# Low part of h by GpSimd from a scaled copy of ScalarE, the square in the other product bank, and a new order on VectorE

## Chip, cores and metric

One core of one Trainium2 chip. The metric is the device time of one execution in microseconds; lower is better.

## The reference

Two scans over 64 time steps, on 64 rows of batch and 512 features, everything in float32. A GRU cell runs over x; its hidden state is added to x. The result drives 64 Runge-Kutta steps of a coupled oscillator, whose q is added again. Both scans start from `cond`.

```python
# GRU cell, per time step
gi = x @ W_ih + b_ih;  gh = h @ W_hh + b_hh
r = sigmoid(i_r + h_r);  z = sigmoid(i_z + h_z)
n = tanh(i_n + r * h_n);  h = (1 - z) * n + z * h
# oscillator, four derivative evaluations (stages) per time step
dq = q - q**3 / 3 - p + drive + tanh(q) @ coupling.T + bias
dp = EPSILON * (q + ALPHA - BETA * p)
```

## The kernel before

All state lies with the features on the 128 partitions, as tiles of 128 x 256 (four blocks of 64 batch rows). Each float32 product is made of three float16 products: a value is scaled by a power of two, rounded to a high part (`h_hi`, `th_hi`, `xs_hi`), and the rest is the low part (`h_lo`, `th_lo`, `xs_lo`); high by low weight, high by high, low by high are summed.

The order on every engine is written out by hand, one instruction list per engine, and semaphores connect them. Time step t (0 to 63) has four stages s. In each, VectorE makes `q` (`stage_q`), ScalarE its tanh `th`, `th_hi` and the square `sq`, VectorE makes `th_lo` (`split_tanh_lo`), the cube term (`stage_cube`), the term y = q - b (`stage_y`) and the seed of the next stage's sums (`seed_e`), and TensorE adds `coupling(t, s)`, 48 matmuls, onto that seed in one of two PSUM banks, `ps_rk[s % 2]`. `th` and `sq` share the PSUM bank `ps_act`, `y_b` and `part` the bank `ps_own`.

Between those products TensorE is filled with independent work. After stages 0 and 1 come 18 matmuls each of `project`, the input projections gi of later chunks of four time steps (steps 1 to 58 only). After stages 2 and 3 come the products of the GRU cell of step t + 2 (`gates_rz`, `gates_n`). The cell of step t + 1 meanwhile runs on ScalarE (`gate_rz`, `gate_n`, `gate_z`, `split_h_hi`), VectorE (`cell_n_rh`, `cell_n_in`, `split_h_lo`) and GpSimd (`cell_d` to `cell_drive`). `start_e` puts the cell's result into the seed of the next step.

x is scaled per chunk of four steps. VectorE takes the largest of each x (`size_x`, until step 49), TensorE sums these over the partitions in four matmuls of one column (`sum_x_sizes`), and `scale_x` makes the power of two in four small operations. This happens in the chunk steps t = 0, 2, 6, ..., 50. ScalarE splits one x in steps 3 to 54 and two in steps 1 and 2 (`xs_hi` and a scaled copy `xs_scaled`, of which GpSimd makes `xs_lo`).

Of the kernel before, what the change touches and what calls it, by code (L numbers as in the profile page):

```python
# [5 lines left out]
P = 128  # L6
# [36 lines left out]
def gru_rk4_kernel(nc, x_in, cond_in, wih_in, whh_in, cpl_in, bih_in, bhh_in, bias_in, out):  # L43
# [15 lines left out]
    with ctx:  # L59
# [6 lines left out]
        def sem(name):  # L66
            return ctx.enter_context(nc.semaphore(name))
# [81 lines left out]
        ps_own = bank("ps_own")  # L149
        th, sq = ps_act[:, 0:KB], ps_act[:, KB:2 * KB]  # L150
        y_b, part = ps_own[:, 0:KB], ps_own[:, KB:2 * KB]

        size_sums = ps_rk[1][:, 300:300 + T // CHUNK + 1]

# [184 lines left out]
        def _(pe):  # L339
# [16 lines left out]
            def coupling(t, s):  # L356
                if s == 0:
                    pe.wait_ge(e1_seeded, t + 1)
                else:
                    pe.wait_ge(e_seeded, 3 * t + s)  # L360
                    if s == 1 and sizes_chunk(t) is not None:
                        c = sizes_chunk(t)
                        sum_x_sizes(c, size_sums[:, c:c + 1])
                pe.wait_ge(th_hi_ready, 4 * t + s + 1)
                product(ps_rk[s % 2], K, cpl_hi, cpl_lo, 0, th_hi, th_lo, rk_summed,
                        before_lo=lambda: pe.wait_ge(th_lo_ready, 4 * t + s + 1))

# [11 lines left out]

            def sum_over_partitions(sums, sizes, count):  # L380
                for i in range(count):
                    mm = nc.tensor.matmul(sums, ones[:, :], sizes[:, i:i + 1], start=False, stop=(i == count - 1),
                                          skip_group_check=True)
                mm.then_inc(size_summed, 1)

            def sum_x_sizes(c, sums):
                pe.wait_ge(x_size_ready, CHUNK * (c + 1))
                sum_over_partitions(sums, x_sizes[:, CHUNK * c:CHUNK * (c + 1)], CHUNK)

# [28 lines left out]
            pe.wait_ge(ones_ready, 3)  # L418
            sum_x_sizes(0, size_sums[:, 0:1])
            wih_sum = size_sums[:, T // CHUNK:T // CHUNK + 1]  # L420
            for k in range(K):
# [61 lines left out]
            second_round(10)  # L483
            sum_x_sizes(1, ps_own[:, 0:1])
            pe.wait_ge(gi_ready, 6)
# [63 lines left out]
        def _(act):  # L549
# [89 lines left out]
            def square(t, s):  # L639

                nc.scalar.activation(sq, q[:, s, :], ACT.Square,  # L641
                                     scale=(STAGE_DT[s] / 3) ** 0.5).then_inc(sq_ready, 1)
# [58 lines left out]
            def step(t):  # L701
# [31 lines left out]
                if more_cells:  # L733
                    split_h_hi(t + 1)
                for u in splits_x(t):
                    split_x_hi(u)
# [20 lines left out]
        def _(dve):  # L757
# [35 lines left out]
            def split_tanh_lo(t, s):  # L793

                dve.wait_ge(th_hi_ready, 4 * t + s + 1)
                dve.wait_ge(sq_ready, 4 * t + s + 1)
                fma(th_lo[:, :], th, TANH_SCALE, th_hi[:, :], th_lo_ready, ALU.subtract)

            def stage_cube(t, s):

                dve.wait_ge(sq_ready, 4 * t + s + 1)
                if s == 1:

                    dve.wait_ge(n_in_ready, min(t + 2, T))
                nc.vector.scalar_tensor_tensor(out=cube[:, :] if s == 0 else part, in0=sq, scalar=-OWN[s], in1=q[:, s, :],  # L805
                                               op0=ALU.add, op1=ALU.mult).then_inc(cube_ready, 1)


            def size_x(u):
# [6 lines left out]
                largest(x_sizes[:, u:u + 1], src, x_size_ready)  # L816

            def scale_x(c, i):
                power = x_pow2[:, c:c + 1]
                sums = ps_own[:, 0:1] if c == 1 else size_sums[:, c:c + 1]  # L820
                if i == 0:
                    dve.wait_ge(size_summed, sums_of(c))
                    nc.vector.tensor_scalar(power, sums, 2.0 ** -60, 2.0 ** -14, op0=ALU.max,
                                            op1=ALU.mult).then_inc(x_scaling, 1)
# [36 lines left out]
            nc.vector.memset(size_sums, 0.0).then_inc(ones_ready, 1)  # L861
            nc.vector.memset(ps_own[:, 0:1], 0.0).then_inc(ones_ready, 1)
            nc.vector.memset(half[:, :], 0.5).then_inc(half_ready, 1)
# [29 lines left out]
            def store_first(g):  # L893
# [16 lines left out]
            dve.wait_ge(size_summed, 2)  # L910
            nc.vector.tensor_scalar(wih_pow2[:, :], size_sums[:, T // CHUNK:T // CHUNK + 1], 2.0 ** -60, 2.0 ** -14, op0=ALU.max,
                                    op1=ALU.mult).then_inc(wih_scaling, 1)
# [175 lines left out]
            def step(t):  # L1088
                more_cells = t + 1 < T
                if t > 0:  # L1090
                    stage_y(t, 0)
                seed_e(t, 1)
                if more_cells:
                    sum_b(t, 0)
                if t > 0:
                    split_tanh_lo(t, 0)
                    stage_cube(t, 0)
# [21 lines left out]
                stage_base(t, 1)  # L1119
                stage_b(t, 1)  # L1120
                stage_q(t, 1)

                c = sizes_chunk(t)
                stage_y(t, 2)
                if c is not None:

                    scale_x(c, 0)
# [8 lines left out]
                if c is not None:  # L1136
                    scale_x(c, 2)
                if more_cells:
                    split_h_lo(t + 1)
                stage_q(t, 2)  # L1140

                end_q_sum(t)
                if more_cells:
                    end_b(t)
                if c is not None:
                    scale_x(c, 3)
                if t + SIZES_AHEAD < T:
# [17 lines left out]
        def _(pool):  # L1165
# [53 lines left out]
            def step(t):  # L1219
# [5 lines left out]
                if more_cells:  # L1225
# [45 lines left out]
```

## Time and profile before

| | |
|---|---|
| median of 3 runs | 939.99 us (939.63 to 940.57) |
| the profiled execution | 939.98 us, its span 938.2 us |
| TensorE clock granted | 1.00 of full speed in the steady part |
| TensorE / VectorE / ScalarE / GpSimd busy | 96% / 94% / 73% / 39% |
| one steady time step | 13.73 us |

The span is what the profiler records from the first to the last instruction; 1.8 us of the execution lie around it. In timelines the first number is the start, the second the duration. Operations of one engine overlap: VectorE's operations of 0.42 us start 0.33 us apart when nothing holds them. Durations end when the result is written.

### The profile page before, as it was taken

How to read it: one execution, taken by the hardware profiler on the slowest of the kernel's cores; microseconds unless marked ns; L12 is line 12 of the kernel's file. 1: busy time of each engine (PE TensorE's matmuls, PEld its weight loads, DVE VectorE, ACT ScalarE, POOL GpSimd, SP SyncE). 2: the span in 40 equal slices, each digit the busy share in tenths (PEclk: the TensorE clock that was granted, in tenths of full speed). 3: DMA queues.
4: the chain of work that ended last, by engine and by line, in shares of the span. 5: the costliest groups of instructions: out<-in, count | busy, mean ns of one | idle time of the engine just before them, and what ended most of it. 6: DMA issues, size and time to landing. Idle time of an engine off the chain costs nothing.

```text
span 938.2 us, 55624 instructions
## 1 busy us (share of the span) xinstructions
PE 905.3 (96%) x23959; PEld 863.2 (92%) x23959; DVE 884.7 (94%) x2372; ACT 681.1 (73%) x1669; POOL 363.1 (39%) x504
## 2 busy tenths in 40 slices
PE   5899999999999999999999999999999999999787
PEld 2689999999999999999999999999999999999774
DVE  7989999999999999999999999999999999999997
ACT  4958777777777777777777777777777777766653
POOL 0014444434434444443443444344344444433331
PEclk9999999999999999999999999999999999999999
DMA  9201111111011011101101110111000000000000
GB/s 341 75 25 32 43 32 33 31 37 33 26 38 32 28 37 32 37 26 38 32 26 37 32 35 29 37 32 31 21 21 26 27 15 26 27 20 20 26 15 14
DMA packets 29333, 35.83 MB, mean 38 GB/s; under 512 B 3616, under 2 KB 27936, under 8 KB 28960
## 3 DMA queue, kind: packets, MB, share of 16 engines
q1 hardware_dynamic: 29088, 32.27, 10.6%
q8 instruction: 189, 3.10, 1.4%
q14 instruction: 56, 0.46, 0.2%
HBM read 23.87 MB, written 8.39 MB: 34 GB/s over the span
## 4 chain that ended last, share of the span: by engine, by line
PE 88%; DVE 7%; issue 2%; ACT 2%; DMA 1%; SPq 0%; DVEq 0%; ACTq 0%
PE ps_rk L350 36%; PE ps_gi L404 25%; PE ps_rz L350 18%; PE ps_n L350 9%; DVE wih_lo L759 1%; DMA gi<-wih_in 1%; DVE q L759 1%; PE ps_gi L413 1%; DVE ps_own L805 1%; ACT ps_act L633 0%; ACT th_hi L637 0%; DVE ps_own L762 0%; DVE whh_lo L759 0%; DVE ps_own L759 0%; ACT gi L576 0%
## 5 line engine op out<-in xcount | busy, mean ns | idle before, releaser
L633 ACT ACTIVATE ps_act<-q 128x256 f32<-128x256 f32 x256 | 98.9, 386 | 157.4 <-DVE q L759 156.1
L404 PE MATMUL ps_gi<-xs_hi,wih_hi 128*128 128x256 f16 x720 | 196.3, 273 | 0.3 <-ACT gi L576 0.3
L404 PE MATMUL ps_gi<-xs_hi,wih_lo 128*128 128x256 f16 x720 | 196.2, 273 | 0.0
L404 PE MATMUL ps_gi<-xs_lo,wih_hi 128*128 128x256 f16 x720 | 196.2, 273 | 0.0
L350 PE MATMUL ps_rk<-th_hi,cpl_lo 128*128 128x64 f16 x4096 | 161.3, 193 | 13.7 <-ACT th_hi L637 12.8
L350 PEld LDWEIGHTS ps_rk<-th_hi,cpl_lo 128*128 128x128 f16 x4096 | 144.0, 98 | 20.2 <-issue 16.7
L350 PE MATMUL ps_rk<-th_lo,cpl_hi 128*128 128x64 f16 x4096 | 161.4, 193 | 0.0
L350 PE MATMUL ps_rk<-th_hi,cpl_hi 128*128 128x64 f16 x4096 | 161.4, 193 | 0.0
L350 PEld LDWEIGHTS ps_rk<-th_hi,cpl_hi 128*128 128x128 f16 x4096 | 137.1, 98 | 0.0
L350 PEld LDWEIGHTS ps_rk<-th_lo,cpl_hi 128*128 128x128 f16 x4096 | 137.1, 98 | 0.0
L759 DVE SCALAR_TENSOR_TENSOR th_lo<-ps_act,th_hi 128x256 f16<-128x256 f32 x256 | 108.1, 422 | 23.3 <-ACT ps_act L641 22.9
L1169 POOL TENSOR_TENSOR ring<-ring,q 128x256 f32<-128x256 f32 x63 | 46.1, 731 | 206.2 <-DVE ps_own L762 206.2
L637 ACT ACTIVATE th_hi<-ps_act 128x256 f16<-128x256 f32 x256 | 98.3, 384 | 8.2
L1172 POOL TENSOR_TENSOR q_step<-q 128x256 f32<-128x256 f32 x64 | 46.8, 731 | 147.8 <-DVE q L759 147.8
L576 ACT ACTIVATE gi<-ps_gi,gi_bias,gi_unscale 128x256 f32<-128x256 f32 x184 | 101.5, 553 | 2.8 <-PE ps_gi L404 1.6
L759 DVE SCALAR_TENSOR_TENSOR ps_rk<-ps_own,minus_y,e 128x256 f32<-128x256 f32 x192 | 94.7, 493 | 6.3
L641 ACT ACTIVATE ps_act<-q 128x256 f32<-128x256 f32 x256 | 97.9, 382 | 0.0
L1169 POOL TENSOR_TENSOR drive<-ring,rk_bias 128x256 f32<-128x256 f32 x63 | 38.7, 614 | 111.0 <-DVE h_lo L759 111.0
L805 DVE SCALAR_TENSOR_TENSOR ps_own<-ps_act,q 128x256 f32<-128x256 f32 x192 | 81.1, 422 | 0.1
L350 PE MATMUL ps_rz<-h_lo,whh_hi 128*128 128x64 f16 x2016 | 79.3, 193 | 0.0
L404 PEld LDWEIGHTS ps_gi<-xs_hi,wih_lo 128*128 128x128 f16 x720 | 70.4, 98 | 8.2
L404 PEld LDWEIGHTS ps_gi<-xs_hi,wih_hi 128*128 128x128 f16 x720 | 70.5, 98 | 7.3 <-ACT gi L576 0.4
(175 smaller groups left out, 2070.5 us busy)
## 6 DMA issues: line engine op xcount, KB each, us to landing
ring<-x_in SPq DMA_DIRECT2D x64, 128.0 KB, 2.3
out<-ring SPq DMA_DIRECT2D x64, 128.0 KB, 1.9
xs_raw<-x_in SPq DMA_DIRECT2D x60, 128.0 KB, 2.2
gi<-wih_in SPq DMA_DIRECT2D x4, 768.0 KB, 8.3
whh_raw<-whh_in SPq DMA_DIRECT2D x4, 768.0 KB, 11.5
cpl_raw<-cpl_in SPq DMA_DIRECT2D x1, 1024.0 KB, 15.6
q<-cond_in SPq DMA_DIRECT2D x1, 128.0 KB, 2.1
h<-cond_in SPq DMA_DIRECT2D x1, 128.0 KB, 8.6
```

Of the source, the lines that this page charges most:

```text
L350: mm = nc.tensor.matmul(ps[:, m * B:(m + 1) * B], w[:, k, w_cols + m * P:w_cols + (m + 1) * P], v[:, k * B:(k + 1) * B], start=False, stop ...
L404: last = nc.tensor.matmul(ps.rearrange("p (j b) -> p j b", j=CHUNK), w[:, k, m * P:(m + 1) * P], v[:, :, k, :], start=(r == 0), stop=(r == ...
L413: nc.tensor.matmul(ps, operand[:, 0:P], operand, start=True, stop=True)
L576: nc.scalar.activation(gi[g // M3 % 2][:, m, :, :].rearrange("p j b -> p (j b)"), piece_place(g), ACT.Identity, bias=gi_bias[:, m:m + 1], ...
L633: nc.scalar.activation(th, q[:, s, :], ACT.Tanh).then_inc(th_ready, 1)
L637: nc.scalar.activation(th_hi[:, :], th, ACT.Copy, scale=TANH_SCALE).then_inc(th_hi_ready, 1)
L641: nc.scalar.activation(sq, q[:, s, :], ACT.Square, scale=(STAGE_DT[s] / 3) ** 0.5).then_inc(sq_ready, 1)
L759: nc.vector.scalar_tensor_tensor(out=dst, in0=a, scalar=c, in1=b, op0=ALU.mult, op1=op1).then_inc(done, 1)
L805: nc.vector.scalar_tensor_tensor(out=cube[:, :] if s == 0 else part, in0=sq, scalar=-OWN[s], in1=q[:, s, :], op0=ALU.add, op1=ALU.mult).th ...
L1169: nc.gpsimd.tensor_tensor(dst, a, b, ALU.add).then_inc(done, 1)
L1172: nc.gpsimd.tensor_tensor(dst, a, b, ALU.subtract).then_inc(done, 1)
```

## The change

Five edits. (1) `split_h_lo` moves from VectorE to GpSimd, which subtracts `h_hi` from `h_scaled`, a float32 copy that ScalarE writes behind `h_hi` (`scale_h`). (2) The square goes to the upper half of the bank that the next stage's product uses, and in stages 0 to 2 ScalarE waits with it until VectorE has written that stage's seed into the same bank. (3) `split_tanh_lo` no longer waits for the square, which lies in another bank than `th` now. (4) VectorE's order: `split_tanh_lo` comes before `sum_b` in stage 0, and directly after `end_q_sum` in stage 3. (5) The sizes are summed by one matmul of four columns, ahead of the third part of `coupling(t, 1)`, into `ps_act`, and VectorE takes the largest of the four sums (`bound_x`) between `stage_b` and `stage_q` of stage 1.

```diff
+        def sq_place(t, s):
+            return ps_act[:, KB:2 * KB] if t == 0 and s == 0 else ps_rk[(s + 1) % 2][:, KB:2 * KB]
...
-            def sum_over_partitions(sums, sizes, count):
...
+                nc.tensor.matmul(sums_place(c), ones[:, :], x_sizes[:, CHUNK * c:CHUNK * (c + 1)], start=(c > 1), stop=True,
+                                 skip_group_check=True).then_inc(size_summed, 1)
...
+            def scale_h(u):
+                act.wait_ge(h_lo_ready, u + 1)
+                nc.scalar.activation(h_scaled[:, :], h[:, :], ACT.Copy, scale=scale[:, MAG_COND:MAG_COND + 1]).then_inc(h_scaled_ready, 1)
...
             def square(t, s):
-                nc.scalar.activation(sq, q[:, s, :], ACT.Square,
+                if s < 3 and (t, s) != (0, 0):
+                    act.wait_ge(e_seeded, 3 * t + s + 1)
+                nc.scalar.activation(sq_place(t, s), q[:, s, :], ACT.Square,
...
             def split_tanh_lo(t, s):
                 dve.wait_ge(th_hi_ready, 4 * t + s + 1)
-                dve.wait_ge(sq_ready, 4 * t + s + 1)
+                if (t, s) == (0, 0):
+                    dve.wait_ge(sq_ready, 1)
...
+            def bound_x(c):
+                dve.wait_ge(size_summed, sums_of(c))
+                nc.vector.tensor_reduce(x_bound[:, c:c + 1], sums_place(c), AX.X, ALU.max).then_inc(x_bound_ready, 1)
...
+            def split_h_lo(u):
+                pool.wait_ge(h_scaled_ready, u)
+                pool.wait_ge(h_hi_ready, u + 2)
+                subtract(h_lo[:, :], h_scaled[:, :], h_hi[:, :], h_lo_ready)
```

On VectorE, the program around stage 3 of a time step without chunk work, from the base of stage 2 to q_raw; before:

```order
L762 TENSOR_TENSOR base<-q,ps_own 128x256 [waits cube_ready]
L759 SCALAR_TENSOR_TENSOR h_lo<-h,scale,h_hi 128x256 [waits h_hi_ready]
L759 SCALAR_TENSOR_TENSOR q<-ps_rk0,rk_unscale,base 128x256 [waits base_ready,rk_summed]
L759 SCALAR_TENSOR_TENSOR q_sum<-q,q_step 128x256 [waits q_ready,q_step_ready]
L759 SCALAR_TENSOR_TENSOR b_raw<-q,ps_own 128x256 [waits q_ready,b_sum_ready]
L844 TENSOR_REDUCE x_sizes<-xs_raw 128x1 [waits xs_loaded1]
L759 SCALAR_TENSOR_TENSOR th_lo<-ps_act,th_hi 128x256 [waits sq_ready,th_hi_ready]
L805 SCALAR_TENSOR_TENSOR ps_own<-ps_act,q 128x256 [waits sq_ready]
L1063 TENSOR_SCALAR b_state<-b_raw 128x256 [waits b_raw_ready]
L759 SCALAR_TENSOR_TENSOR base<-q_sum,ps_own 128x256 [waits q_sum_ready,cube_ready]
L759 SCALAR_TENSOR_TENSOR e1_raw<-b_state,drive 128x256 [waits b_ready,drive_ready]
L759 SCALAR_TENSOR_TENSOR q_raw<-ps_rk1,rk_unscale,base 128x256 [waits base_ready,rk_summed]
```

and after the change, on the same engine at the same place:

```order
L779 TENSOR_TENSOR base<-q,ps_own 128x256 [waits cube_ready]
L776 SCALAR_TENSOR_TENSOR q<-ps_rk0,rk_unscale,base 128x256 [waits base_ready,rk_summed]
L776 SCALAR_TENSOR_TENSOR q_sum<-q,q_step 128x256 [waits q_ready,q_step_ready]
L776 SCALAR_TENSOR_TENSOR th_lo<-ps_act,th_hi 128x256 [waits th_hi_ready]
L776 SCALAR_TENSOR_TENSOR b_raw<-q,ps_own 128x256 [waits q_ready,b_sum_ready]
L823 SCALAR_TENSOR_TENSOR ps_own<-ps_rk0,q 128x256 [waits sq_ready]
L865 TENSOR_REDUCE x_sizes<-xs_raw 128x1 [waits xs_loaded1]
L1086 TENSOR_SCALAR b_state<-b_raw 128x256 [waits b_raw_ready]
L776 SCALAR_TENSOR_TENSOR base<-q_sum,ps_own 128x256 [waits q_sum_ready,cube_ready]
L776 SCALAR_TENSOR_TENSOR e1_raw<-b_state,drive 128x256 [waits b_ready,drive_ready]
L776 SCALAR_TENSOR_TENSOR q_raw<-ps_rk1,rk_unscale,base 128x256 [waits base_ready,rk_summed]
```

The row of h_lo is gone, th_lo has moved two rows up, to directly behind q_sum, and the cube (`ps_own<-...,q`) reads the square from `ps_rk0`.

On ScalarE, stage 2 of a time step, from the tanh to the second part of the x split (`ps_act<-q` and `ps_rk1<-q` behind th_hi are the square); before:

```order
L633 ACTIVATE ps_act<-q 128x256 [waits q_ready]
L637 ACTIVATE th_hi<-ps_act 128x256 [waits th_ready]
L641 ACTIVATE ps_act<-q 128x256
L602 ACTIVATE h_hi<-h,scale 128x256 [waits h_ready]
L562 ACTIVATE xs_hi1<-xs_raw,x_scale 128x256 [waits gi_summed,x_scaling,xs_loaded9]
L568 ACTIVATE xs_scaled<-xs_raw,x_scale 128x256 [waits xs_lo_ready]
```

and after the change:

```order
L647 ACTIVATE ps_act<-q 128x256 [waits q_ready]
L651 ACTIVATE th_hi<-ps_act 128x256 [waits th_ready]
L657 ACTIVATE ps_rk1<-q 128x256 [waits e_seeded]
L612 ACTIVATE h_hi<-h,scale 128x256 [waits h_ready]
L616 ACTIVATE h_scaled<-h,scale 128x256 [waits h_lo_ready]
L572 ACTIVATE xs_hi1<-xs_raw,x_scale 128x256 [waits gi_summed,x_scaling,xs_loaded9]
L578 ACTIVATE xs_scaled<-xs_raw,x_scale 128x256 [waits xs_lo_ready]
```

The square has a wait for `e_seeded` in front of it, and a fifth operation, `h_scaled`, stands between `h_hi` and the x split.

On GpSimd, the cell's last operations of a time step after the change, from the new h to the split of x:

```order
L1193 TENSOR_TENSOR h<-z_part,n_gate 128x256 [waits h_lo_ready,z_part_ready]
L1193 TENSOR_TENSOR ring<-ring,h 128x256 [waits h_ready,x_loaded3]
L1196 TENSOR_TENSOR h_lo<-h_scaled,h_hi 128x256 [waits h_hi_ready,h_scaled_ready]
L1193 TENSOR_TENSOR drive<-ring,rk_bias 128x256 [waits x1_ready]
L1196 TENSOR_TENSOR xs_lo1<-xs_scaled,xs_hi1 128x256 [waits xs_scaled_ready,xs_hi_ready]
```

Before, the row of h_lo was not there, and drive waited for `h_lo_ready`.

## Rows read from the trace of the kernel before

**Rows 1.** The page's first part: busy time, share of the span, instructions.

```profile
PE 905.3 (96%) x23959; PEld 863.2 (92%) x23959; DVE 884.7 (94%) x2372; ACT 681.1 (73%) x1669; POOL 363.1 (39%) x504
```

**Rows 2.** The chain of waits, steady part: start, us, what.

```profile
112.61 1.40 PE ps_rk L350 x48
...
126.34 1.40 PE ps_rk L350 x48
...
143.56 0.08 PE ps_rk L382 x4
```

**Rows 3.** Timeline of VectorE in one steady time step.

```profile
400.40 0.30 DVE L1006 TENSOR_SCALAR q<-q_raw 128x256 f32<-128x256 f32 x1
...
403.39 0.48 DVE L759 SCALAR_TENSOR_TENSOR q<-ps_rk,rk_unscale,cube 128x256 f32<-128x256 f32 x1
...
404.18 0.42 DVE L762 TENSOR_TENSOR ps_own<-q,ps_own 128x256 f32<-128x256 f32 x1
404.63 0.49 DVE L759 SCALAR_TENSOR_TENSOR ps_rk<-ps_own,minus_y,e 128x256 f32<-128x256 f32 x1
...
405.44 0.42 DVE L805 SCALAR_TENSOR_TENSOR ps_own<-ps_act,q 128x256 f32<-128x256 f32 x1
...
406.76 0.47 DVE L759 SCALAR_TENSOR_TENSOR q<-ps_rk,rk_unscale,base 128x256 f32<-128x256 f32 x1
...
409.80 0.48 DVE L759 SCALAR_TENSOR_TENSOR h_lo<-h,scale,h_hi 128x256 f16<-128x256 f32 x1
410.19 0.48 DVE L759 SCALAR_TENSOR_TENSOR q<-ps_rk,rk_unscale,base 128x256 f32<-128x256 f32 x1
...
411.89 0.42 DVE L759 SCALAR_TENSOR_TENSOR th_lo<-ps_act,th_hi 128x256 f16<-128x256 f32 x1
...
413.62 0.48 DVE L759 SCALAR_TENSOR_TENSOR q_raw<-ps_rk,rk_unscale,base 128x256 f32<-128x256 f32 x1
```

**Rows 4.** Timeline of ScalarE in the same step: gate_rz, and the square of stage 3.

```profile
401.74 0.68 ACT L598 ACTIVATE rz<-ps_rz,half_unscale 128x512 f32<-128x512 f32 x1
...
411.41 0.38 ACT L641 ACTIVATE ps_act<-q 128x256 f32<-128x256 f32 x1
```

**Rows 5.** Timeline of ScalarE in step 1, from stage 2's square to stage 3's.

```profile
77.32 0.38 ACT L641 ACTIVATE ps_act<-q 128x256 f32<-128x256 f32 x1
77.62 0.50 ACT L602 ACTIVATE h_hi<-h,scale 128x256 f16<-128x256 f32 x1
...
79.62 0.55 ACT L576 ACTIVATE gi<-ps_gi,gi_bias,gi_unscale 128x256 f32<-128x256 f32 x1
80.07 0.37 ACT L633 ACTIVATE ps_act<-q 128x256 f32<-128x256 f32 x1
80.48 0.38 ACT L637 ACTIVATE th_hi<-ps_act 128x256 f16<-128x256 f32 x1
80.76 0.38 ACT L641 ACTIVATE ps_act<-q 128x256 f32<-128x256 f32 x1
```

**Rows 6.** Timeline of a step without projections, q1 to next q1; last brackets: idle before.

```profile
871.09 0.48 DVE L759 SCALAR_TENSOR_TENSOR q<-ps_rk,rk_unscale,cube 128x256 f32<-128x256 f32 x1
...
872.02 0.39 ACT L637 ACTIVATE th_hi<-ps_act 128x256 f16<-128x256 f32 x1
...
872.55 0.63 PE L350 MATMUL ps_rk<-th_hi,cpl_lo 128*128 128x64 f16 x16 [1.51 <-ACT th_hi L637]
...
884.58 0.48 DVE L759 SCALAR_TENSOR_TENSOR q<-ps_rk,rk_unscale,cube 128x256 f32<-128x256 f32 x1
```

**Rows 7.** Timeline of GpSimd and TensorE around h_lo, in the step of rows 3.

```profile
410.36 0.61 POOL L1169 TENSOR_TENSOR drive<-ring,rk_bias 128x256 f32<-128x256 f32 x1 [1.68 <-DVE h_lo L759]
...
410.93 0.85 POOL L1172 TENSOR_TENSOR xs_lo<-xs_scaled,xs_hi 128x256 f16<-128x256 f32 x1
...
411.78 0.40 PE L350 MATMUL ps_rz<-h_lo,whh_hi 128*128 128x64 f16 x8
```

**Rows 8.** Timeline of VectorE in a chunk step: the first scale operation.

```profile
421.44 0.15 DVE L823 TENSOR_SCALAR x_pow<-ps_rk 128x1 f32<-128x1 f32 x1
```

More of the change, by code:

```diff
@@ L88, in gru_rk4_kernel @@
         x_sizes = sb("x_sizes", [P, T], BF16)
+        x_bound = sb("x_bound", [P, T // CHUNK])
         x_pow2 = sb("x_pow2", [P, T // CHUNK])
@@ L131, in gru_rk4_kernel @@
         h_lo = sb("h_lo", [P, KB], F16)
+        h_scaled = sb("h_scaled", [P, KB])
         rz = sb("rz", [P, 2 * KB])
@@ L149, in gru_rk4_kernel @@
         ps_own = bank("ps_own")
-        th, sq = ps_act[:, 0:KB], ps_act[:, KB:2 * KB]
+        th = ps_act[:, 0:KB]
         y_b, part = ps_own[:, 0:KB], ps_own[:, KB:2 * KB]
-        size_sums = ps_rk[1][:, 300:300 + T // CHUNK + 1]
+        size_sums = ps_rk[1][:, 300:300 + CHUNK + 1]
         half_rz = [ps_rz[:, 0:KB], ps_rz[:, KB:2 * KB]]
@@ L191, in gru_rk4_kernel @@
         size_summed = sem("size_summed")
+        x_bound_ready = sem("x_bound_ready")
         x_scaling = sem("x_scaling")
@@ L214, in gru_rk4_kernel @@
         h_lo_ready = sem("h_lo_ready")
+        h_scaled_ready = sem("h_scaled_ready")
         x1_ready = sem("x1_ready")
@@ L254, in x_rounds, with sums_place @@
             return 16 * ((u - SLOTS) // X_SLOTS + 1)
+        def sq_place(t, s):
+            return ps_act[:, KB:2 * KB] if t == 0 and s == 0 else ps_rk[(s + 1) % 2][:, KB:2 * KB]
+        def sums_place(c):
+            if c < 2:
+                return (size_sums[:, 0:CHUNK], ps_own[:, 0:CHUNK])[c]
+            return ps_act[:, KB:KB + CHUNK]
         def sums_of(c):
@@ L360, in coupling, with before_lo @@
                     pe.wait_ge(e_seeded, 3 * t + s)
+                pe.wait_ge(th_hi_ready, 4 * t + s + 1)
+                def before_lo():
+                    pe.wait_ge(th_lo_ready, 4 * t + s + 1)
                     if s == 1 and sizes_chunk(t) is not None:
[L362 to L366, printed above, removed]
+                        sum_x_sizes(sizes_chunk(t))
+                product(ps_rk[s % 2], K, cpl_hi, cpl_lo, 0, th_hi, th_lo, rk_summed, before_lo=before_lo)
             def gates_rz(u, first=0, end=None):
@@ L378, in gates_n, with sum_x_sizes @@
                 product(ps_n, K, whh_hi, whh_lo, 8 * P, h_hi, h_lo, n_summed)
-            def sum_over_partitions(sums, sizes, count):
[L381 to L386, printed above, removed]
+            def sum_x_sizes(c):
                 pe.wait_ge(x_size_ready, CHUNK * (c + 1))
-                sum_over_partitions(sums, x_sizes[:, CHUNK * c:CHUNK * (c + 1)], CHUNK)
+                nc.tensor.matmul(sums_place(c), ones[:, :], x_sizes[:, CHUNK * c:CHUNK * (c + 1)], start=(c > 1), stop=True,
+                                 skip_group_check=True).then_inc(size_summed, 1)
             def project(first, lo, hi):
@@ L418, in _ @@
             pe.wait_ge(ones_ready, 3)
-            sum_x_sizes(0, size_sums[:, 0:1])
-            wih_sum = size_sums[:, T // CHUNK:T // CHUNK + 1]
+            sum_x_sizes(0)
+            wih_sum = size_sums[:, CHUNK:CHUNK + 1]
             for k in range(K):
@@ L483, in _ @@
             second_round(10)
-            sum_x_sizes(1, ps_own[:, 0:1])
+            sum_x_sizes(1)
             pe.wait_ge(gi_ready, 6)
@@ L734, in step @@
                     split_h_hi(t + 1)
+                    scale_h(t + 1)
                 for u in splits_x(t):
@@ L804, in stage_cube @@
                     dve.wait_ge(n_in_ready, min(t + 2, T))
-                nc.vector.scalar_tensor_tensor(out=cube[:, :] if s == 0 else part, in0=sq, scalar=-OWN[s], in1=q[:, s, :],
+                nc.vector.scalar_tensor_tensor(out=cube[:, :] if s == 0 else part, in0=sq_place(t, s), scalar=-OWN[s], in1=q[:, s, :],
                                                op0=ALU.add, op1=ALU.mult).then_inc(cube_ready, 1)
@@ L816, in size_x @@
                 largest(x_sizes[:, u:u + 1], src, x_size_ready)
+            def bound_x(c):
+                dve.wait_ge(size_summed, sums_of(c))
+                nc.vector.tensor_reduce(x_bound[:, c:c + 1], sums_place(c), AX.X, ALU.max).then_inc(x_bound_ready, 1)
             def scale_x(c, i):
                 power = x_pow2[:, c:c + 1]
-                sums = ps_own[:, 0:1] if c == 1 else size_sums[:, c:c + 1]
                 if i == 0:
-                    dve.wait_ge(size_summed, sums_of(c))
-                    nc.vector.tensor_scalar(power, sums, 2.0 ** -60, 2.0 ** -14, op0=ALU.max,
+                    dve.wait_ge(x_bound_ready, c + 1)
+                    nc.vector.tensor_scalar(power, x_bound[:, c:c + 1], 2.0 ** -60, 2.0 ** -14, op0=ALU.max,
                                             op1=ALU.mult).then_inc(x_scaling, 1)
@@ L861, in _ @@
             nc.vector.memset(size_sums, 0.0).then_inc(ones_ready, 1)
-            nc.vector.memset(ps_own[:, 0:1], 0.0).then_inc(ones_ready, 1)
+            nc.vector.memset(ps_own[:, 0:CHUNK], 0.0).then_inc(ones_ready, 1)
             nc.vector.memset(half[:, :], 0.5).then_inc(half_ready, 1)
@@ L868, in _ @@
                 size_x(u)
+            bound_x(0)
             for i in range(3):
@@ L910, in _ @@
             dve.wait_ge(size_summed, 2)
-            nc.vector.tensor_scalar(wih_pow2[:, :], size_sums[:, T // CHUNK:T // CHUNK + 1], 2.0 ** -60, 2.0 ** -14, op0=ALU.max,
+            nc.vector.tensor_scalar(wih_pow2[:, :], size_sums[:, CHUNK:CHUNK + 1], 2.0 ** -60, 2.0 ** -14, op0=ALU.max,
                                     op1=ALU.mult).then_inc(wih_scaling, 1)
@@ L963, in _ @@
             split_whh_lo(2)
+            bound_x(1)
             for i in range(4):
@@ L1092, in step @@
                 seed_e(t, 1)
+                if t > 0:
+                    split_tanh_lo(t, 0)
                 if more_cells:
@@ L1095, in step @@
                 if t > 0:
-                    split_tanh_lo(t, 0)
                     stage_cube(t, 0)
@@ L1120, in step @@
                 stage_b(t, 1)
+                c = sizes_chunk(t)
+                if c is not None:
+                    dve.wait_ge(rk_summed, 4 * t + 2)
+                    bound_x(c)
                 stage_q(t, 1)
-                c = sizes_chunk(t)
                 stage_y(t, 2)
@@ L1137, in step @@
                     scale_x(c, 2)
-                if more_cells:
-                    split_h_lo(t + 1)
                 stage_q(t, 2)
                 end_q_sum(t)
+                if c is not None:
+                    scale_x(c, 3)
+                split_tanh_lo(t, 3)
                 if more_cells:
                     end_b(t)
-                if c is not None:
-                    scale_x(c, 3)
+                stage_cube(t, 3)
                 if t + SIZES_AHEAD < T:
                     size_x(t + SIZES_AHEAD)
-                split_tanh_lo(t, 3)
-                stage_cube(t, 3)
                 if more_cells:
@@ L1229, in step @@
                     cell_x1(t + 1)
-                if more_cells:
-                    pool.wait_ge(h_lo_ready, t + 3)
+                    split_h_lo(t + 1)
                     cell_drive(t + 1)
```

## Prediction

> **What bounds the kernel now.** I read the page first. TensorE is busy 96% of the span and VectorE 94% [rows 1], so the page alone does not say which of them sets the pace. The chain of waits does: in the steady part it runs through matmuls alone, and one step's first coupling product follows the last one's by 126.34 - 112.61 = 13.73 us [rows 2]. Once in four steps the sums over partitions add 0.08 us. So four steps take about 4 x 13.73 + 0.08 = 55.0 us on TensorE.
>
> How far behind is the next bound? Projections end with step 58, and after them TensorE waits for th_hi [rows 6]. There a step takes 884.58 - 871.09 = 13.49 us [rows 6], and that is VectorE and ScalarE handing q around. These steps have no x splits and no size of x. So the second circle has only 0.24 us of room a step under TensorE's 13.73. Whatever lengthens that circle by more becomes time, in nearly every step. What it takes off VectorE inside that room is worth nothing while TensorE sets the pace.
>
> **The change, as links of that circle.** I call q1, q2, q3 and q_raw the starts of VectorE's four stage results in a step, and follow the changed order from one to the next, with start-to-start distances from the rows.
>
> Hand-overs between engines: a VectorE result reaches a waiting ScalarE about 0.04 us after its end, and ScalarE's reaches a waiting VectorE after 0.10 (the square ends at 411.41 + 0.38 = 411.79 [rows 4], th_lo starts at 411.89 [rows 3]). TensorE starts 0.15 after th_hi's end (872.40 to 872.55 [rows 6]). Four VectorE operations from the cube on take 406.76 - 405.44 = 1.32, so 0.33 each [rows 3].
>
> q1 to q2. y starts 0.79 after q1, the seed of e 0.45 later (404.18, 404.63), and takes 0.49 [rows 3]. In the changed kernel the square waits for this seed, so it starts at 0.79 + 0.45 + 0.49 + 0.04 = 1.77 and ends at 2.15 (0.38 each [rows 4]). The cube needs it: 2.25. Cube, sum of b, base and b step are 1.32: q2 at 3.57. Now it is 406.76 - 403.39 = 3.37 [rows 3]. The split th_lo is hidden inside the wait for the square.
>
> q2 to th_lo of stage 3. y needs q2's end (0.51), the seed follows at 0.98 and ends at 1.47, the square starts at 1.51. Behind it on ScalarE stand h_hi, the new h_scaled, one x split of two copies, the store of gi, and only then the tanh of stage 3. The distances are 0.30 from square to h_hi, 0.40 for each copy (77.62 to 79.62 is five of them), 0.45 from the gi store to the tanh (79.62 to 80.07), 0.41 to th_hi and 0.38 until that ends [rows 5]. So the tanh starts at 1.51 + 0.30 + 4 x 0.40 + 0.45 = 3.86, th_hi ends at 4.65, and th_lo starts at 4.75. Does q3 hold it back instead? th_hi of stage 2 ends 0.51 + 0.80 after q2, the product starts 0.15 later, and q3 comes 1.61 after a product's start. That distance is taken from one product: TensorE's row for stage 3 needs 1.40 for 48 matmuls [rows 2] and some 0.2 for the last to land. So q3 is at 3.07 and its tanh could start at 3.59. ScalarE's own queue is 0.27 later and decides. Before, the same queue had no h_scaled and a square 0.29 earlier, and q3 came last.
>
> th_lo of stage 3 to q_raw. VectorE's new order puts th_lo directly after q_sum, ahead of the b_raw and the size of x which used to fill that time. It therefore idles, and all that it has moved behind comes after: th_lo, b_raw, cube, size of x at 0.33 each, clip of b 0.20, base and e1_raw 0.33 each: 2.18. In the trace th_lo to q_raw is 413.62 - 411.89 = 1.73 [rows 3], with two operations fewer between them.
>
> q_raw to the next q1. Clip 0.51 later, y 0.34 (the clip's 0.30 and the hand-over), seed 0.45; its end 0.49, hand-over 0.04, square to gate_rz 0.30, gate_rz 0.68 [rows 4], hand-over 0.10. Then rz * n can start, and the b step and q1 follow at 0.33 each: 3.57. The clip starts 400.40 and q1 403.39 now, 2.99 apart [rows 3], against 3.06 in this sum. Here gate_rz is behind the waiting square, and VectorE waits for gate_rz.
>
> The circle is 3.57 + 4.75 + 2.18 + 3.57 = 14.07 us. TensorE's need is 13.73. **So TensorE stops being the bound and a step grows by 0.34 us.** Taking h_lo off VectorE removes 410.19 - 409.80 = 0.39 [rows 3], but in exactly the place where VectorE then waits for TensorE, so the circle keeps none of it.
>
> **The other terms.** In a chunk step the new bound_x and the first scale operation stand between links of the circle. An operation on one column takes 0.15 and is overlapped [rows 8]; I take 0.12 each, 0.24 together, bounds 0 and 0.30. Four steps then take 4 x 14.07 + 0.24 = 56.52 against 55.0: +1.52. Steps 2 to 49 are twelve such groups: +18.2. Steps 1 and 2 split two x each, so that ScalarE's queue is 0.80 longer. Before, that fitted exactly: the tanh of step 1 started right behind the gi store at 80.07 [rows 5]. Now it adds 0.8 twice, and step 1 its own 0.34: +1.9. From step 50 there is no size of x (0.33 less in the circle): 0.01 a step and 0.2 for the chunk step 50, +0.3. From step 55 there is no x split: the tanh of stage 3 waits for q3 again at 3.59, th_lo comes at 4.48, the circle is 13.47, and TensorE or a circle of the old length bounds. So nothing for the last nine steps, save the last without cell work, where th_lo waits no more for the square: -0.2. The prologue gets one bound_x between lo splits, 0.1. The three matmuls fewer per sum save at most 15 x 0.06 = 0.9, but only where TensorE bounds, which is steps that it no longer bounds: 0. The sum is 18.2 + 1.9 + 0.3 - 0.2 + 0.1 = +20.3 on the profiled execution of 939.98, which stands 0.01 from the median. **Forecast 960.3 us, its own range 954 to 967**, which is the circle at 14.07 +0.12 or -0.12 in some 53 steps.
>
> **GpSimd.** The subtract is costed by its twin xs_lo, 0.85; GpSimd idles 1.68 until drive at 410.36 [rows 7]. In the changed timeline the h_scaled copy ends at 2.71 after q2, h_lo at about 3.64, and the matmul that reads h_lo (411.78, or 5.02 after q2 in this step [rows 7, 3]) has over 1 us left. drive follows 0.6 later, needed at 6.6. Off the path: 0. Were that cover gone, the price would be at most 0.85 a step.
>
> **A rule against this sum.** The rows show VectorE nearly without gaps, 406.76 to 405.44 being four operations back to back [rows 3]. The Trainium skill, "Perfetto Trace Analysis", section "Optimizing Scalar/DVE Operations", says that when VectorE is saturated, moving some work to ScalarE or even GpSimd may make sense; by it this change would gain. No run here shows yet which of the two holds, and it is the first rival below.
>
> **Rivals.**
> Shorter queue, no new wait (faster). VectorE's load decides and not the order of its waits: the circle of the late steps falls from 13.49 by the 0.39 of h_lo in steps 59 to 62 (-1.6), the steady steps stay TensorE's and lose 0.06 in each of 13 chunk steps (-0.8), the last step 0.2: 937.4 us. For it speaks VectorE's 94%. Against it: the square's wait for the seed is in the instruction stream, and in stage 2 a square with no wait of its own starts 0.51 + 0.41 + 0.28 = 1.20 after q2 [rows 5], 0.3 before the seed's end lets it. It decides once the two waits and the copy cost under 0.24 a step together.
> No measurable change. The same waits, but some links are 0.3 shorter in sum, so that the circle stays at TensorE's 13.73: 939.5. What I count between two engines is seen from single rows, which speaks for some error, but not 0.3.
> A part of it. The circle at 13.85 to 13.9: +0.15 in 48 steps and the double splits, 945 to 953.
> More than it. ScalarE's square now writes into the bank which the next product and VectorE also use, and GpSimd has one more operation; if either costs 0.2 a step beyond the waits, or h_lo comes late to TensorE, it is 970 to 985.
>
> **Numbers.** The likeliest, 0.70. Faster, 0.09. No change, 0.05. A part, 0.09. More, 0.07. The bound of telling from no change is 0.2%, 1.9 us. Leaving out the first two and the far ends of the last two, the range is 948 to 972. Faster 0.09, same 0.05, slower 0.86.
>
> **What would show it.** Right: in the steady steps a step of 14.0 to 14.2 us and TensorE idle about 0.35 before the first coupling product, waiting for th_hi; VectorE idle 0.5 or more before th_lo of stage 3; ScalarE's square starting at the seed's end; tanh of stage 3 with no idle time ahead of it. Wrong: TensorE still without gaps at 13.73, or the idle time of VectorE before the cube near zero, or TensorE waiting for h_lo.

## Result: slower by 1.9%, and the profile after

| | before | changed |
|---|---|---|
| median of 5 runs | 940.36 us (939.63 to 940.86) | 959.0 us (955.91 to 959.93) |
| profiled execution, its span | 939.98, 938.2 us | 956.91, 955.1 us |
| steady step / chunk step | 13.73 / 13.86 us | 14.01 / 14.16 us |

The ratio to the kernel before is 1.0193, 95% interval 1.0174 to 1.0211. The forecast was 960.3 us, range 948 to 972. The profiled execution lies near the lower end of its kernel's runs, so what follows explains 16.9 us of difference, not the 18.6 of the medians. The runs of the changed kernel spread over 4.0 us, those of before over 1.2; the cause of that spread is open.

A step is measured here from one start of q1 (VectorE, `q<-ps_rk,rk_unscale,cube`) to the next.

The first part of the page of the changed kernel, which answers to [rows 1], and its chain of waits by engine:

```profile
PE 912.9 (96%) x23911; PEld 862.1 (90%) x23911; DVE 877.1 (92%) x2325; ACT 716.9 (75%) x1732; POOL 401.8 (42%) x567
...
DVE 36%; PE 31%; ACT 18%; issue 15%; DMA 1%; SPq 0%; DVEq 0%; ACTq 0%
```

The shares of busy time hardly moved: TensorE still shows 96%. The chain tells it. Before, it ran through matmuls in the steady part [rows 2]; now TensorE holds 31% of the whole chain, and none of the steady step that follows. In order of time, one step of that chain (start, us, what; "issue" is time between two operations):

```profile
500.47 0.49 DVE q L776
...
501.44 0.50 DVE ps_rk L776
...
502.29 0.49 ACT h_hi L612
502.79 0.40 ACT h_scaled L616
503.19 0.40 ACT xs_hi L572
503.59 0.40 ACT xs_scaled L578
503.98 0.45 ACT gi L586
504.44 0.28 ACT ps_act L647
...
504.74 0.39 ACT th_hi L651
...
505.16 0.04 DVE th_lo L776
...
507.35 0.49 DVE q_raw L776
...
508.66 0.50 DVE ps_rk L776
...
509.19 0.39 ACT ps_rk L657
509.58 0.61 ACT rz L608
...
512.19 0.50 DVE ps_rk L776
...
512.72 0.40 ACT ps_rk L657
```

There is no matmul in it. It goes from the result (`DVE q`) over the seed (`DVE ps_rk`) and what stands behind the square on ScalarE, through h_hi, h_scaled, the x split and the store of gi, to the tanh and th_hi of stage 3; from there over VectorE's queue behind th_lo to q_raw; then seed, square (`ACT ps_rk L657`), gate_rz, and again seed and square of stage 1. That is the circle which the forecast walks.

VectorE's timeline of one step, to be laid beside [rows 3]:

```profile
412.39 0.47 DVE L776 SCALAR_TENSOR_TENSOR q<-ps_rk,rk_unscale,cube 128x256 f32<-128x256 f32 x1
...
413.63 0.49 DVE L776 SCALAR_TENSOR_TENSOR ps_rk<-ps_own,minus_y,e 128x256 f32<-128x256 f32 x1
414.03 0.41 DVE L776 SCALAR_TENSOR_TENSOR th_lo<-ps_act,th_hi 128x256 f16<-128x256 f32 x1
414.57 0.43 DVE L823 SCALAR_TENSOR_TENSOR ps_own<-ps_rk,q 128x256 f32<-128x256 f32 x1
...
415.91 0.47 DVE L776 SCALAR_TENSOR_TENSOR q<-ps_rk,rk_unscale,base 128x256 f32<-128x256 f32 x1
...
419.03 0.48 DVE L776 SCALAR_TENSOR_TENSOR q<-ps_rk,rk_unscale,base 128x256 f32<-128x256 f32 x1
...
420.59 0.42 DVE L776 SCALAR_TENSOR_TENSOR th_lo<-ps_act,th_hi 128x256 f16<-128x256 f32 x1 [0.37 <-ACT th_hi L651]
...
422.79 0.48 DVE L776 SCALAR_TENSOR_TENSOR q_raw<-ps_rk,rk_unscale,base 128x256 f32<-128x256 f32 x1
...
426.39 0.47 DVE L776 SCALAR_TENSOR_TENSOR q<-ps_rk,rk_unscale,cube 128x256 f32<-128x256 f32 x1
```

ScalarE's of the same step, the squares of stages 1 and 2 (idle time before them in brackets), and the queue to the tanh of stage 3:

```profile
414.15 0.39 ACT L657 ACTIVATE ps_rk<-q 128x256 f32<-128x256 f32 x1 [0.45 <-DVE ps_rk L776]
...
417.41 0.39 ACT L657 ACTIVATE ps_rk<-q 128x256 f32<-128x256 f32 x1 [0.19 <-DVE ps_rk L776]
...
418.13 0.49 ACT L616 ACTIVATE h_scaled<-h,scale 128x256 f32<-128x256 f32 x1
...
419.33 0.54 ACT L586 ACTIVATE gi<-ps_gi,gi_bias,gi_unscale 128x256 f32<-128x256 f32 x1
419.78 0.37 ACT L647 ACTIVATE ps_act<-q 128x256 f32<-128x256 f32 x1
```

TensorE's last product ahead of the next step, and the step's first:

```profile
423.90 0.63 PE L364 MATMUL ps_n<-h_lo,whh_hi 128*128 128x64 f16 x16
424.65 0.63 PE L364 MATMUL ps_rk<-th_hi,cpl_lo 128*128 128x64 f16 x16
```

The links, forecast and measured:

| link | forecast | measured |
|---|---|---|
| q1 to q2 | 3.57 | 3.52 |
| q2 to th_lo of stage 3 | 4.75 | 4.68 |
| th_lo to q_raw | 2.18 | 2.20 |
| q_raw to q1 | 3.57 | 3.60 |
| sum | 14.07 | 14.00 |

The first two links came out 0.05 and 0.07 short, and one hand-over from ScalarE to VectorE in each accounts for it: the cube starts 0.03 after the square's end (414.15 + 0.39 = 414.54, then 414.57), and th_lo 0.03 after th_hi's, where the forecast had 0.10 for each.

Of the signs that were named, the square starts at the seed's end, and the tanh of stage 3 has no idle time before it. Sixteen matmuls take 0.47 on TensorE (48 take 1.40 [rows 2]), so that it stands still for 424.65 - 423.90 - 0.47 = 0.28 us: 14.01 less 13.73, and somewhat under the "about 0.35". Two signs came out weaker. VectorE waits 0.37 for th_hi in stage 3, not "0.5 or more": q_sum before it takes 0.74 and not 0.66, and q3 comes 3.12 after q2, not 3.07. Before the cube of stage 1 VectorE is idle for 414.57 - 414.03 - 0.41 = 0.13 us. That is not far from the "near zero" which was to count against the forecast, but the square that the cube needs ends only 0.03 before it.

### The profile page after: what moved, and what is told of

Read it like the earlier page. It is cut to its first block, busy times and chain, and to the rows that moved or that the text cites. A ratio compares the mean times of both kernels' runs of the same rounds, so it can differ in the third digit from the quotient of the medians.

```text
span 955.1 us, 55380 instructions
## 1 busy us (share of the span) xinstructions
PE 912.9 (96%) x23911; PEld 862.1 (90%) x23911; DVE 877.1 (92%) x2325; ACT 716.9 (75%) x1732; POOL 401.8 (42%) x567
## 4 chain that ended last, share of the span: by engine, by line
DVE 36%; PE 31%; ACT 18%; issue 15%; DMA 1%; SPq 0%; DVEq 0%; ACTq 0%
PE ps_rk L364 13%; PE ps_gi L414 9%; DVE ps_rk L776 7%; PE ps_rz L364 6%; DVE ps_own L779 5%; ACT ps_rk L657 4%; DVE q L776 3%; ACT rz L608 3%; PE ps_n L364 2%; DVE q_raw L776 2%; DVE x_sizes L865 2%; DVE ps_own L776 2%; DVE b_sum L776 2%; ACT gi L586 2%; DVE b_raw L776 2%
## 5 line engine op out<-in xcount | busy, mean ns | idle before, releaser
L647 ACT ACTIVATE ps_act<-q 128x256 f32<-128x256 f32 x256 | 97.0, 379 | 74.8 <-DVE q L776 73.4
L657 ACT ACTIVATE ps_rk<-q 128x256 f32<-128x256 f32 x255 | 98.6, 387 | 48.6 <-DVE ps_rk L776 42.1
L823 DVE SCALAR_TENSOR_TENSOR ps_own<-ps_rk,q 128x256 f32<-128x256 f32 x192 | 82.6, 430 | 16.6
L1196 POOL TENSOR_TENSOR h_minus_n<-h,n_gate 128x256 f32<-128x256 f32 x63 | 46.1, 732 | 83.1 <-ACT n_gate L620 83.1
```

The lines of the kernel that those rows point to most:

```text
L647: nc.scalar.activation(th, q[:, s, :], ACT.Tanh).then_inc(th_ready, 1)
L657: nc.scalar.activation(sq_place(t, s), q[:, s, :], ACT.Square, scale=(STAGE_DT[s] / 3) ** 0.5).then_inc(sq_ready, 1)
L1196: nc.gpsimd.tensor_tensor(dst, a, b, ALU.subtract).then_inc(done, 1)
```

## Experiments

Each was timed together with the kernel before on the same chip; the chips differ between some of the experiments. Step lengths are those of its profile.

| kernel | us, median | ratio to before, 95% | steady / chunk step |
|---|---|---|---|
| changed | 959.0 | 1.0193 (1.0174 to 1.0211) | 14.01 / 14.16 |
| e1 square in SBUF | 939.87 | 1.0000 (0.999 to 1.0009) | 13.74 / 13.76 |
| e2 old order | 941.14 | 1.0014 (1.0004 to 1.0024) | 13.73 / 13.83 |
| e3 h_lo moved only | 939.82 | 0.9999 (0.999 to 1.0009) | 13.73 / 13.83 |
| e4 gi store later | 947.81 | 1.0087 (1.0072 to 1.0102) | 13.79 / 14.15 |
| e5 h_lo back | 957.0 | 1.0184 (1.017 to 1.0198) | 13.98 / 14.33 |
| e6 order only | 982.37 | 1.0452 (1.0437 to 1.0466) | 14.45 / 14.57 |
| e7 e1 and e2 | 937.84 | 0.998 (0.997 to 0.9989) | 13.73 / 13.75 |
| e8 square moved only | 943.14 | 1.0031 (1.0018 to 1.0043) | 13.73 / 14.01 |

**e1: the square in SBUF, no wait for the seed.**

```diff
-            return ps_act[:, KB:2 * KB] if t == 0 and s == 0 else ps_rk[(s + 1) % 2][:, KB:2 * KB]
+            return sq[:, :]
...
-                if s < 3 and (t, s) != (0, 0):
-                    act.wait_ge(e_seeded, 3 * t + s + 1)
```

> The changed kernel with the square in a tile of its own in SBUF, so that ScalarE doesn't wait for the seed. Theory (a circle of waits of 14.0 us against TensorE's 13.73): stage 1 gives back 0.22, the queue ahead of the tanh of stage 3 about 0.2, gate_rz 0.1, so the circle falls to about 13.45 and TensorE bounds again: steps of 13.73, 939.5 to 941.5 us in all (steps 1 and 2 still 0.5 longer). Rival A (the longer queue on ScalarE alone does it, the wait for the seed is harmless): unchanged at 956 to 960, or slower by the longer write to SBUF. Rival B (sharing the bank with the products slows accesses): 940 too, but with shorter durations of cube or of the matmuls beside it.

Measured 939.87 us and steps of 13.74. With the wait and the shared bank gone, the whole loss of the steady part is gone. Steps 1 and 2 still take 14.21 and 14.32, and steps 59 to 61 13.36 against 13.50. ScalarE writes the square directly behind th_hi:

```profile
411.75 0.38 ACT L652 ACTIVATE th_hi<-ps_act 128x256 f16<-128x256 f32 x1
412.03 0.41 ACT L656 ACTIVATE sq<-q 128x256 f32<-128x256 f32 x1
```

Rival A falls. Rival B (the shared bank slows accesses) is not borne out, though place and wait changed together here: the matmuls into ps_rk take 193 ns in both kernels, and the cube term of stages 1 to 3 became longer without the shared bank (509 ns on the mean against 430), not shorter. That mean hides two lengths, 0.42 in stages 1 and 3 and mostly 0.62 to 0.81 in stage 2; the last section shows what makes the difference.

**e2: VectorE's old order in the changed kernel** (the cut shows stage 3; in stage 0 `sum_b` goes ahead of `split_tanh_lo` again).

```diff
                 end_q_sum(t)
-                if c is not None:
-                    scale_x(c, 3)
-                split_tanh_lo(t, 3)
                 if more_cells:
                     end_b(t)
-                stage_cube(t, 3)
+                if c is not None:
+                    scale_x(c, 3)
                 if t + SIZES_AHEAD < T:
                     size_x(t + SIZES_AHEAD)
+                split_tanh_lo(t, 3)
+                stage_cube(t, 3)
```

> The changed kernel with VectorE's old order in stages 0 and 3 (size of x and b_raw before th_lo again). Theory: th_hi of stage 3 still comes 4.65 us after q2, but b_raw and the size fill the time before it; q_raw then follows TensorE's product at 6.4 instead of 6.88 after q2, the circle is about 13.55 and TensorE bounds: 13.73 a step, 940 to 942 us. Rival A (order is harmless, the waits for the seed and the copy cost by themselves): still 950 or more. Rival B (bank sharing): still 955 or more.

Measured 941.14 us, and both rivals fall. The waits for the seed and the copy are still there, and 18 us are gone. VectorE has work until th_hi is there, as th_lo starts without idle time:

```profile
410.80 0.48 DVE L776 SCALAR_TENSOR_TENSOR q<-ps_rk,rk_unscale,base 128x256 f32<-128x256 f32 x1
412.59 0.41 DVE L776 SCALAR_TENSOR_TENSOR th_lo<-ps_act,th_hi 128x256 f16<-128x256 f32 x1
414.29 0.48 DVE L776 SCALAR_TENSOR_TENSOR q_raw<-ps_rk,rk_unscale,base 128x256 f32<-128x256 f32 x1
```

q3 to q_raw is 3.49 here, against 422.79 - 419.03 = 3.76 in the changed kernel.

**e3: only h_lo moved**, on the kernel before (`split_h_lo` on GpSimd, `scale_h` behind `split_h_hi`).

```diff
                 if more_cells:
                     split_h_hi(t + 1)
+                    scale_h(t + 1)
...
-                if more_cells:
-                    split_h_lo(t + 1)
                 stage_q(t, 2)
```

> The kernel before with only the low part of h moved to GpSimd and the scaled copy on ScalarE. Theory: the copy makes ScalarE's queue end when q3 comes anyway, so steady steps stay at 13.73, the four steps without projections get 0.3 to 0.4 us shorter (q3 no longer behind h_lo), steps 1 and 2 cost 0.2 to 0.4 more: 938.3 to 939.8 us. Rival C (GpSimd's and ScalarE's extra operation is what cost the time): 14.0 a step, 950 or more.

Measured 939.82 us, no difference to before that the runs can tell. Steady steps stay at 13.73, steps 1 and 2 are 13.90 and 14.00 against 13.73 and 13.86, and steps 59 to 61 take 13.43, 0.07 less than before, where 0.3 to 0.4 was expected. So 0.39 us less on VectorE in every step is worth nothing that these runs can tell while TensorE bounds, and rival C falls.

**e4: the middle store of gi behind the square of stage 3**, in the changed kernel, so that the queue ahead of the tanh is shorter.

```diff
-                if more_pieces:
-                    store_gi(first + 1)
                 tanh(t, 3)
                 tanh_hi(t, 3)
                 square(t, 3)
+                if more_pieces:
+                    store_gi(first + 1)
```

> The changed kernel with the middle store of gi behind the square of stage 3, so that ScalarE's queue ahead of the tanh of stage 3 is 0.4 us shorter. Theory: the tanh then waits for q3 (3.58 after q2 instead of 3.87), the circle falls by 0.27 to 13.75, steps 13.75 and chunk steps 13.9: 943 to 946 us. Rival A' (ScalarE's queue is not on the circle): unchanged at 956 to 960.

Measured 947.81 us, some 2 above the range expected. The steady step is right (13.79 for 13.75), and rival A' falls: the tanh of stage 3 (`ps_act<-q`) now starts 0.04 after q3's end, and VectorE waits 0.15 for th_hi instead of 0.37.

```profile
413.91 0.48 DVE L776 SCALAR_TENSOR_TENSOR q<-ps_rk,rk_unscale,base 128x256 f32<-128x256 f32 x1
414.43 0.39 ACT L647 ACTIVATE ps_act<-q 128x256 f32<-128x256 f32 x1
```

```profile
415.27 0.42 DVE L776 SCALAR_TENSOR_TENSOR th_lo<-ps_act,th_hi 128x256 f16<-128x256 f32 x1 [0.15 <-ACT th_hi L651]
```

The chunk step is what was mis-sized, 14.15 for 13.9. With less idle time before th_lo the fourth scale operation, directly ahead of it in the new order, no longer disappears in it. From q3 to th_lo the next chunk step takes 429.44 - 427.82 = 1.62 us, against 415.27 - 413.91 = 1.36 in this one:

```profile
428.89 0.62 DVE L855 TENSOR_TENSOR gi_unscale<-x_pow,wih_pow 128x1 f32<-128x1 f32 x1
```

The same operation takes 0.29 in chunk steps of the kernel before; the last section comes back to it.

**e5: the edit of the title undone**, h_lo on VectorE again, everything else as changed.

```diff
-                    scale_h(t + 1)
...
+                if more_cells:
+                    split_h_lo(t + 1)
                 stage_q(t, 2)
```

> The changed kernel with the edit of its title undone: h_lo made by VectorE again ahead of q3, no scaled copy on ScalarE; the square's place, its waits and VectorE's new order stay. Theory: q3 then comes 3.31 after q2 behind h_lo, the tanh of stage 3 at 3.82 against 3.87 with the copy, so the circle falls only by 0.05 to 13.96, steps 1 and 2 by 0.4: 953 to 956 us. Rival C (the work moved to ScalarE and GpSimd is what costs): 13.73 a step, 940 to 942 us.

Measured 957.0 us: the loss stays without the moved operation, and rival C falls. The steady step is 13.98 for 13.96; chunk steps of 14.33 put the time above the range. h_lo stands in front of q3 again, and the tanh waits for q3:

```profile
417.59 0.48 DVE L775 SCALAR_TENSOR_TENSOR h_lo<-h,scale,h_hi 128x256 f16<-128x256 f32 x1
417.99 0.48 DVE L775 SCALAR_TENSOR_TENSOR q<-ps_rk,rk_unscale,base 128x256 f32<-128x256 f32 x1
```

```profile
418.50 0.39 ACT L647 ACTIVATE ps_act<-q 128x256 f32<-128x256 f32 x1 [0.26 <-DVE q L775]
```

From q2 (414.67) that tanh is at 3.83; with the copy it is at 419.78 - 415.91 = 3.87. The copy on ScalarE takes h_lo's place in the circle to within 0.04 us.

**e6: only the new order**, on the kernel before: the lines of e2 the other way round.

> The kernel before with only VectorE's new order in stages 0 and 3; th_lo still waits for the square, which is in the bank of the tanh. Theory: th_lo directly behind q_sum now holds b_raw, cube, size and clip back until the square's end, 1.72 after q3, and in stage 0 it holds b_sum back in the same way. The links are 3.37 + 3.43 + 3.92 + 3.70 = 14.42 us, 0.69 over TensorE's need: 974 to 982 us, slower than the whole change. Rival A (the order is harmless, the square's wait for the seed costs): 940 to 942 us.

Measured 982.37 us, 0.4 above the range expected, and steps of 14.45 for 14.42: a reordering without one operation more costs more than twice what the whole change costs. Rival A falls. Here th_lo waits for the square in both places, first in stage 3, then in stage 0 of the next step:

```profile
415.88 0.42 DVE L759 SCALAR_TENSOR_TENSOR th_lo<-ps_act,th_hi 128x256 f16<-128x256 f32 x1 [0.65 <-ACT ps_act L641]
...
420.18 0.42 DVE L759 SCALAR_TENSOR_TENSOR th_lo<-ps_act,th_hi 128x256 f16<-128x256 f32 x1 [0.30 <-ACT ps_act L641]
```

**e7: e1 and e2 together.** The two diffs above on the changed kernel.

> The changed kernel with the square in SBUF and VectorE's old order: h_lo by GpSimd, th_lo without the wait for the square, one matmul for the sums. Theory: the circle is below 13.2, every step with projections is 13.73, chunk steps 13.76 instead of 13.86, steps 1 and 2 cost nothing, and the four steps without projections take about 12.95 instead of 13.49: 936 to 938 us, below both kernels. If taking h_lo off VectorE gives nothing even there, 939 to 940.

Measured 937.84 us, below both kernels: 0.998 of before (0.997 to 0.9989). The windows from 110 to 740 us show TensorE without a gap and VectorE with 600 of 630 us (columns: the stretch, its length, busy time of PE, PEld, DVE, ACT, POOL, granted clock, DMA share, GB/s):

```profile
110.00:740.00 630.00, 630.00 (x17064) 611.15 (x17061) 600.20 (x1612) 495.37 (x1239) 303.43 (x414) 1.00 0.11 31
```

Chunk steps are 13.75 against 13.86 in the kernel before, and steps 59 to 61 13.36 against 13.50, not the 12.95 that I had expected.

**e8: the square's place and its wait alone**, with h_lo on VectorE and the old order (the diffs of e5 and e2 on the changed kernel; the sum in one matmul stays).

> The changed kernel with h_lo back on VectorE and VectorE's old order too; what stays of the change is the square in the other product bank with its wait for the seed, th_lo without a wait for the square, and the sum of sizes in one matmul. Theory: the waits for the seed lengthen q1 to q2 to 3.52 and q_raw to q1 to 3.60, but with the old order q_raw follows 6.5 after q2, 13.6 in sum, under TensorE's 13.73: 939.5 to 942 us. Rival A (the wait for the seed costs by itself): 945 or more.

Measured 943.14 us, above the range expected and below rival A's 945. The steady step is 13.73 as expected, but chunk steps are 14.01. In a steady step VectorE has 0.13 us of room left, just ahead of q_raw; in the chunk step bound_x and the scale operations use it up, and the step grows by 0.28. bound_x starts 0.07 ahead of q2, where nothing stands in between in a steady step:

```profile
422.11 0.15 DVE L837 TENSOR_REDUCE x_bound<-ps_act 128x1 f32<-128x4 f32 x1
422.18 0.47 DVE L775 SCALAR_TENSOR_TENSOR q<-ps_rk,rk_unscale,base 128x256 f32<-128x256 f32 x1
```

Its profile also has one late step 1.5 us longer (15.23), and why is open.

Laid beside e2, which has h_lo on GpSimd and is otherwise the same kernel, this shows the one place where the moved operation pays: chunk steps are 13.83 there against 14.01. It costs in steps 1 and 2, 14.32 and 14.39 against 13.93 and 14.00.

## Why the forecast held, point by point

**What bounds.** Shown. TensorE without gaps before; a circle over VectorE and ScalarE of 14.0 after. e3 shows that VectorE's load is not a price by itself while TensorE bounds.

**The square's wait for the seed.** Shown: 0.45 and 0.19 of idle time on ScalarE, and e1, which takes away the wait and the shared bank, takes away the whole loss of the steady steps. **The new order of stage 3.** Shown by e2 and e6. **The copy on ScalarE.** Its place in the circle is shown by the chain; that it costs no more than h_lo did there, by e5. No cause is the only one: the circle was 0.28 too long, and the wait for the seed or the order is each enough to bring it under 13.73; the gi store brings it to 13.79. That undoing either saves all does not mean that each costs all. e5 shows that the wait and the order together are enough: 13.98 with h_lo on VectorE. The sum in one matmul was never taken out by itself.

**Chunk steps.** The term was mis-sized: 0.24 forecast, 14.16 - 14.01 = 0.15 measured in the changed kernel. The group of four steps thus grew by 14.16 + 3 x 14.01 - 55.05 = 1.14 for 1.52 forecast. Of the missing 0.38, 0.24 is the circle (14.01 for 14.07), 0.09 this term and 0.05 the base of 55.0, which left out that a chunk step takes 13.86 and not 13.81.

**Steps 1 and 2.** 14.81 and 14.88 against 13.73 and 13.86: +1.08 and +1.02. Over a steady and a chunk step of the changed kernel that is 0.80 and 0.72 for the double x split, where the sum had 0.8 twice.

**The late steps.** This step of the forecast failed: "the circle is 13.47", so nothing. Steps 59 to 62 took 13.64 on average against 13.50, +0.56 together. The chain of the changed kernel shows the link that I left out, TensorE's own filler between two coupling products:

```profile
892.53 1.56 PE ps_rk L364 x48
894.10 2.10 PE ps_rz L364 x72
896.20 1.41 PE ps_rk L364 x48
...
897.63 0.49 DVE q_raw L776
```

From q2 (891.08) to q_raw are 6.55 us over TensorE, where I had counted 4.48 + 1.85 = 6.33 over VectorE. With 3.52 and 3.62 for the other links that is the 13.69 of two of these steps. In e1 and e7 TensorE's filler sets the floor of these steps too, on a longer way, from stage 2's product to the next step's first; for e7 I had expected 12.95. Steps 50 to 58 did not grow (-0.03 together) where the sum had +0.3.

**Prologue.** q1 of step 0 was 0.4 us later, for 0.1 forecast. It also lies between 52.6 and 53.8 us in the other kernels' profiles, so I don't read a cause into it. Step 0 added another 0.16.

**The sum as a whole.** In the profiled execution steps 3 to 49 grew by 13.8 us, steps 1 and 2 by 2.1, what lies before them by 0.6 and steps 59 to the end by 0.4, 16.9 together for 20.3 forecast. The sum had too much for the steps of the circle and too little for both ends, and these errors partly cancel. The 960.3 is 1.3 above the median of 959.0, but 3.4 above the execution whose profile is explained here; that it lies so near to the median is in part luck.

**Rivals.** "Shorter queue, no new wait" fell with the run: the operation was taken from VectorE where VectorE waits anyway. The Trainium skill, "Perfetto Trace Analysis", section "Optimizing Scalar/DVE Operations", says that such a move may make sense where VectorE is saturated. Before the change VectorE was 94% busy without being the bound, and there the move gave nothing (e3, 0.9999). "More than it" fell too: h_lo on GpSimd took 0.67 us and was ready 1.3 us before TensorE's first matmul on it, at 420.63:

```profile
418.70 0.67 POOL L1196 TENSOR_TENSOR h_lo<-h_scaled,h_hi 128x256 f16<-128x256 f32 x1 [0.46 <-ACT h_scaled L616]
```

## What to carry to other kernels

A page that shows two engines at 95% does not say which one bounds, nor how much room the second circle of waits has; find a stretch where the first engine's filler is missing and measure the circle there (13.49 against 13.73 here), and see in the chain that the first engine is not in it: in the changed kernel these same steps ran through TensorE again. Then follow the changed instruction order once around with start-to-start distances. A wait in front of an operation costs what stands behind it on that engine, and an early place in the queue for an operation whose input comes late costs all the work that could have gone first.

## What the runs showed of the hardware

A VectorE operation that reads two tiles from SBUF and a GpSimd operation lengthen each other where they meet, and in these rows it is the later one that grows. Two steps of e1:

```profile
411.15 0.67 POOL L1195 TENSOR_TENSOR xs_lo<-xs_scaled,xs_hi 128x256 f16<-128x256 f32 x1
411.26 0.84 DVE L775 SCALAR_TENSOR_TENSOR q_sum<-q,q_step 128x256 f32<-128x256 f32 x1
...
424.98 0.41 DVE L775 SCALAR_TENSOR_TENSOR q_sum<-q,q_step 128x256 f32<-128x256 f32 x1
425.00 0.92 POOL L1195 TENSOR_TENSOR xs_lo<-xs_scaled,xs_hi 128x256 f16<-128x256 f32 x1
```

All 34 q_sum of e1 that started during an xs_lo were long (0.68 to 0.89 us, against 0.41), and all 20 xs_lo that started during a q_sum took 0.85 or more; of the other 34 all but one, which the profile shows joined to a second, took 0.67 or 0.68. That is also why xs_lo takes 0.85 in the kernels before and after, where q_sum is always running when it starts (q_sum runs from 410.59 to 411.25 where xs_lo starts at 410.93 [rows 7]). h_lo, its twin in shapes and types, takes only 0.67 in the changed kernel, where it meets no such operation.

The cube term shows that the place of the operand matters. With the square in SBUF (e1), the 55 cubes that started during GpSimd's add into ring took 0.62 to 0.81, and the 137 others 0.42 to 0.43; GpSimd's h - n, which starts just behind a cube, took 0.97 where the kernel before shows 0.73. With the square in PSUM no cube was over 0.43, beside GpSimd or not. The Trainium skill, "SBUF — State Buffer", section "SBUF: two separate sides", names a port pair that a VectorE operation with two SBUF inputs and a GpSimd operation that reads SBUF both need, and says that the one that starts first has it until it is done. The rows agree in which of the two grows.

So q_sum took 0.65 us in the kernel before and 0.76 in the changed one on the mean, and 0.42 in the last step before, where GpSimd has nothing to do beside it. In the steady steps of the changed kernel VectorE waits behind q_sum anyway. On the path is gi_unscale in the chunk steps of e4: in the new order it starts 0.25 us after xs_lo does (428.64) and takes 0.62 for one column. In the kernel before, with b_raw between, it starts some 0.6 after xs_lo and takes 0.29.
